# A graph layer with an FFN: GpSimd issues a pair of gathers only when all but the last pair ahead of it have landed in SBUF

### What is the reference?

```python
h = layernorm(x)                                        # per node
agg = segment_sum(h[src], dst, num_segments=6250)       # 106,250 rows gathered and summed
neigh = agg / max(deg, 1)
z = h @ W_self + b_self + neigh @ W_neigh
z = layernorm(z) * gamma + beta
x = x + where(z >= 0, z, alpha * z) + h
y = layernorm(x)
x = x + down(silu(gate(y)) * up(y))                     # ternary weights in groups of 128, FFN width 1408
```

### What does the change do?

Before the first gather of a pair, from the third pair on, GpSimd also waits until the pair before the last one has landed. Each gather adds 16 to its pair's semaphore, so a use of a pair of slots adds 32.

```diff
                     g = b * STEPS + j
                     if g % 2 == 0 and g >= RING:
                         pool.wait_ge(p_used, used_count((g - RING) // 2))
+                    if g % 2 == 0 and g >= 4:
+                        pool.wait_ge(gathered[(g // 2 - 2) % (RING // 2)], 32 * ((g // 2 - 2) // (RING // 2) + 1))
                     gather(g % RING, idx[:, b % 4, j:j + 1], gathered[g % RING // 2])
```

### What did one profiled run look like?

The page is one execution under the profiler, slowest core; times in us unless marked ns, Lnnn a source line. Parts: engine busy times, 40 slices in busy tenths (PEclk is TensorE's granted clock), DMA queues, the critical chain, the costliest instruction groups (busy, mean ns, idle before and its releaser), DMA issues.

```text
span 1591.3 us, 23912 instructions
## 1 busy us (share of the span) xinstructions
PE 1375.9 (86%) x7407; PEld 572.4 (36%) x7408; DVE 1028.0 (65%) x2254; ACT 1162.7 (73%) x2250; POOL 968.1 (61%) x944
## 2 busy tenths in 40 slices
PE   7949997978887998988989899898997979879797
PEld 3425443434432342433434334243332322323343
DVE  8897962646656575665756757657566565664876
ACT  5426750104877888897989888897987979969796
POOL 1672326767776777666777677776767777674000
PEclk9979999988898999999999999999998989989999
DMA  8926938999887898878889888888787787885101
GB/s 299 292 91 174 291 116 303 313 296 312 235 258 204 235 268 230 235 225 230 250 250 246 230 246 265 234 252 234 225 239 217 239 239 223 224 236 147 40 14 39
DMA packets 199792, 353.94 MB, mean 222 GB/s; under 512 B 92380, under 2 KB 94144, under 8 KB 199666
## 3 DMA queue, kind: packets, MB, share of 16 engines
q0 software_dynamic: 70560, 231.27, 51.3%
q1 hardware_dynamic: 129106, 121.15, 25.7%
HBM read 295.79 MB, written 39.62 MB: 211 GB/s over the span
## 4 chain that ended last, share of the span: by engine, by line
PE 41%; ACT 23%; POOL 10%; issue 9%; DVE 8%; DMA 8%; SPq 1%; DVEq 0%; ACTq 0%; POOLq 0%
ACT f_ps L1162 15%; PE f_ps L860 13%; PE f_ps L1067 10%; POOL rows L811 10%; PE f_ps L1068 9%; PE agg_ps L968 7%; DMA rows<-node_table,idx 4%; DMA x1T<-hsx 2%; ACT acc L1172 2%; ACT hT L1187 2%; DVE nmr L1257 2%; ACT hsx L1192 1%; ACT work L1203 1%; ACT yT L1177 1%; ACT hsx L1212 1%
## 5 line engine op out<-in xcount | busy, mean ns | idle before, releaser
L811 POOL DMA_INDIRECT rows<-node_table,idx x882 | 879.3, 997 | 350.8 <-issue 269.5
L1162 ACT ACTIVATE f_ps<-f_ps,ratio 128x512 f32<-128x512 f32 (+2 forms) x1305 | 778.4, 701 | 165.8 <-PE f_ps L1068 164.8
L1067 PE MATMUL f_ps<-x1T,tern 128*128 128x512 f16 (+2 forms) x1144 | 423.1, 374 | 65.4 <-ACT f_ps L1162 28.6
L1068 PE MATMUL f_ps<-x1T,tern 128*128 128x512 f16 (+2 forms) x1144 | 420.4, 371 | 0.0
L968 PE MATMUL agg_ps<-rows,hot 128*32 128x512 f16 x2646 | 182.3, 418 | 68.6 <-DMA rows<-node_table,idx 27.8
L1067 PE MATMUL f_ps<-hT,tern 128*128 128x512 f16 (+2 forms) x572 | 214.9, 378 | 27.5 <-ACT f_ps L1162 23.4
L1067 PEld LDWEIGHTS f_ps<-x1T,tern 128*128 128x128 f16 x1144 | 112.8, 99 | 309.0 <-ACT f_ps L1162 137.9
L1509 DVE SCALAR_TENSOR_TENSOR acc<-f_ps,scl,acc 128x512 f32<-128x512 f32 (+2 forms) x143 | 102.3, 716 | 186.2 <-PE f_ps L1068 135.6
L1068 PE MATMUL f_ps<-hT,tern 128*128 128x512 f16 (+2 forms) x572 | 212.5, 374 | 0.0
L1068 PEld LDWEIGHTS f_ps<-x1T,tern 128*128 128x128 f16 x1144 | 113.8, 99 | 86.3 <-issue 15.1
L968 PEld LDWEIGHTS agg_ps<-rows,hot 128*32 128x32 f16 x2646 | 77.4, 102 | 170.5 <-DMA rows<-node_table,idx 43.3
(11 more groups left out here) (186 smaller groups left out, 1669.4 us busy)
## 6 DMA issues: line engine op xcount, KB each, us to landing
rows<-node_table,idx POOLq DMA_INDIRECT x882
hsx<-own_rows SPq DMA_DIRECT2D x49, 256.0 KB
hsx<-in_x SPq DMA_DIRECT2D x48, 256.0 KB
out_nodes<-work SPq DMA_DIRECT2D x48, 256.0 KB, 3.9
node_table<-work SPq DMA_DIRECT2D x30, 256.0 KB, 4.3
xj<-xnt_rows SPq DMA_DIRECT2D x26, 256.0 KB
acc<-own_rows SPq DMA_DIRECT2D x23, 256.0 KB, 4.9
own_rows<-acc SPq DMA_DIRECT2D x23, 256.0 KB, 6.2
```

What stands on the lines that cost most here:

```text
L811: pool.indirect_dma_start(out=rows[:, at, :], out_offset=None, in_=table[:, :], in_offset=bass.IndirectOffsetOnAxis(ap=of, axis=0)).then_i ...
L1067: pe.matmul(to, lhs, parts[0], start=g == 0, stop=False, skip_group_check=True)
L1068: pe.matmul(to, lhs, parts[1], start=False, stop=True, skip_group_check=True).then_inc(p_ff, 1)
L1162: act.activation(ps, ps, ACT.Copy, scale=ratio[:, w if up else 2, j:j + 1]).then_inc(a_scaled, 1)
```

### How fast was the old version?

| | before |
|---|---|
| median of 3 runs | 1585.46 us (1582.02 to 1597.75) |
| profiled execution, its own time | 1593.07 us |
| its span in the profile | 1591.3 us |
| PE busy | 1375.9 us (86%) |
| ACT busy | 1162.7 us (73%) |
| DVE busy | 1028.0 us (65%) |
| POOL busy | 968.1 us (61%), 879.3 us of it in the 882 gathers of L811 |
| DMA queue of the gathers (q0) | 231.27 MB, 51.3% of 16 engines' span |
| DMA queue of the other transfers (q1) | 121.15 MB, 25.7% |

### Faster or slower?

Run time went up by 13.3%.

The changed kernel takes 1804.56 us (median of 10 runs, 1793.66 to 1809.61), the kernel before 1589.88 us in the runs beside it: 1.1325 times as long by the means of the runs (1802.8 and 1591.9 us), with a 95% interval of 1.1286 to 1.1365.

The account below looks back on a forecast made before the run. GpSimd's gather stream, held by landing times with four gathers in flight, was to bound the kernel: 1.53 us a gather makes 1350 us instead of 1215, so 1585 + 135 = 1720 us, range 1600 to 1880.

Parts of the forecast that it names:

- The stream has about 10% of slack: GpSimd's 882 gathers: 1.38 us each, while GpSimd alone could keep 1.25 us; only 81.3 us are spent waiting for buffers.
- Four gathers take 1.25 us plus the landing time: Gather stream under the added wait: 2.10 us a gather with landing 7.13 us, 1.86 with 6.2, 1.64 with 5.3.
- between direct transfers: Gather landing estimated at 5.3 us, between two rows of direct 256 KB transfers, which land in 3.9 to 6.2 us.
- I take 1.53 us a gather: Gather stream: estimate below 1.64 us for overlapping buffer waits and quicker landings away from transposes; 1350 us, 135 more.
- the formula's 1.64: Gather stream: us a gather with a 5.3 us landing, making the stream 1445 us instead of 1215.
- All of it lies on the path, as the tail stays: Whole kernel: all 135 us added to the gather stream lengthen it, since the tail after the last gather stays.
- The strongest rival: Gather stream: landings of 3.9 us, four gathers in 5.15 us, wait mostly hidden, about 1580 us; chance of within 1% 0.12.
- The landings of 7.13, 10.43 and 11.85 us: Gathers in the old kernel's chain of waits, issue to landing; 7.13 us gives 2.10 us a gather as upper bound.

### Why was the prediction right, and which term was off?

Forecast were 1720 us, slower, and a range of 1600 to 1880; measured were 1804.56 us. Direction and range held, but the cost was forecast as 135 us and measured as about 211 us (0.1325 x 1590).

**The main cause** is that four gathers in flight do not cover the time in which a gather lands and GpSimd takes up the next. Before the change no gather waited for a landing; now 306.3 us of GpSimd's idle time, in 254 pieces, end with one (the ordinary gap of 0.30 us in each), and the stream of 882 gathers went from 1214.9 to 1415.3 us. Running with other depths shows it: with two gathers in flight the kernel takes 2939.75 us, with four 1804.56, with six 1600.97, with ten 1591.57, and before the change (up to 22) 1589.88. The kernels with six and ten have nearly as many added waits as the changed one (438 and 436 against 439) and lose half a per cent and nothing, so the wait as an instruction is not the price; the depth is.

**"The stream has about 10% of slack": near, and it was used up.** The slack was 7%: 81.3 us of waits for buffers in 1214.9 us. The 10% took every issue at the median of 0.946 us, and the mean is 0.997. Of the 81.3 us 12.4 are left. An ordinary turn, in which four gathers are issued, lasts 5.55 us and just fits the old pace of 1.38 us a gather. The loss comes from the turns with a longer landing, up to 7.56 us. The ring of 22 slots took up most of these: before the change TensorE stood idle for 27.8 us before the sums' matmuls until gathers landed, and now for 210.4 us.

**"Four gathers take 1.25 us plus the landing time": right in form, with a term missing and the landing too long.** Between a landing and the start of the next gather pass 0.74 us, and the forecast had nothing for them. The landing time was taken as 5.3 us, between direct transfers, and the completion records of 415 of the 441 pairs give 4.20 us in the mean. The two errors nearly cancelled: 1.25 + 5.3 = 6.55 us forecast, 1.25 + 0.74 + 4.20 = 6.19 us by the records and 6.43 us for the mean turn measured, or 1.64 and 1.61 us a gather. That was luck. With the true landing the same formula gives 1.25 + 4.20 = 5.45 us, or 1.36 us a gather, which is no slower than before; and a replay of the stream with its recorded landings and issue times, in which the next gather starts at the very landing, comes to 1287.6 us, an estimate, 73 us above the old stream and not 200.

**The step that was off in the sum: "I take 1.53 us a gather".** It took 0.11 us off the formula's 1.64, for waits that overlap and for quick stretches. Overlap with buffer waits gives no discount: the length of the new stream is the number of gathers times the new pace, whatever the old one was made of. Quicker landings were there, but not because of the transposes: with these replaced by plain copies the mean landing is 4.18 us instead of 4.20. And what quick landings gave back, the missing 0.74 us took again. At 1415.3 us against the 1350 forecast, the stream holds 65 of the 76 us by which the cost was under-forecast. The other 11 us: the spans of the two profiled executions lie 194.8 us apart and the means of the runs 211, which is 16 us more, and outside the stream 5.6 us were gained.

**"All of it lies on the path, as the tail stays": right.** Outside the stream the kernel had 376.4 us and has 370.8.

**The strongest rival, that a gather with few others ahead lands in 3.9 us, as the quickest direct transfers do, and the kernel takes 1580 us: fell for two reasons.** The median landing was no slower, 3.87 us by the records. But the 0.74 us come on top (1.25 + 0.74 + 3.87 = 5.86 us, already 1.47 us a gather), and it is the mean and not the median that adds up. Its second half, that a shorter queue lets the other transfers through sooner, is without worth: `out_nodes` lands in 3.6 us instead of 3.9, and with ten in flight the kernel is not faster (1.0003, 0.9975 to 1.003).

**The landings of 7.13, 10.43 and 11.85 us were rightly taken as upper bounds only.** They are the three longest of the eight gathers in the chain of waits, which picks those that hurt; the other five took 5.2 to 5.8 us, as these two:

```profile
436.56 5.36 DMA rows<-node_table,idx
...
1231.64 5.19 DMA rows<-node_table,idx
```

The completion records of the same trace, whole for 406 of the 441 pairs, give the second gather 4.42 us in the median and 4.73 us in the mean, with 11.85 us as the longest.

### What carries over to other kernels?

The stream of gathers, with n of them allowed in flight, moved them at about (landing time + wake-up of the issuer, the 0.74 us from a landing to the next start, + 1.25 us from the first to the second gather of a pair) / n each, unless the issuer's own pace or the buffers were slower: with 2 and 4 in flight 2.91 and 1.61 us a gather were measured, and with 6 the stream was at 1.39, near the 1.38 at which issuing, the buffers and the rest of the kernel hold it without any cap. Use the mean landing, not the median, and leave room for long ones: here six in flight, whose issue takes 7.5 us, still cost 0.5%, and ten, whose issue takes 12.5 us, cost nothing that the interval of 0.3% shows. Do not leave the wake-up out: it was 0.74 us a turn, and about 80 of the 200 us by the replay. Take no discount from the sum for waits that the old kernel had, once the new wait alone sets the pace.

### What did the runs show of the hardware?

- A gather of 128 rows of 2 KB lands in no less than 3.1 us from the start of its issue, even with only its partner in flight and the DMA engines 40% busy; an ordinary one takes 3.56 us with four in flight, and one of as many rows and half the bytes 2.72 to 2.87 us. The depth matters little: the second gather of a pair lands in 3.58 us in the median with two in flight, 3.87 with four and 4.42 with up to 22 (over all 441 pairs, 415 and 406 of them). A line through 3.56 and 2.8 us leaves about 2.0 us for no bytes, an estimate, with the issue of 0.95 us in it. The Trainium skill, "DMA: Bandwidth & Descriptors", section "Anatomy of one DMA — SWDGE (gpsimd) path", states a fixed part of about 2.0 us plus bytes at 436 GB/s, which is an estimate of 2.6 us for 256 KB. The fixed part agrees with the line; the part for bytes does not, since 128 KB more cost 0.7 to 0.8 us here and 0.3 us by the page, and the measurement decides.
- From a landing to the start of the next gather GpSimd took 0.74 us (804.86 to 805.60; with two in flight 0.74 us in the median of 440 waits), while between gathers that wait for nothing the gap is 0.30 us. With ten in flight, where the landings waited for came in time, the gap at a wait was 0.3 us too, so only a wait that really holds GpSimd has this price.
- TensorE's granted clock fell with the waits. In the changed kernel it was 0.91 between 700 and 1600 us against 0.97 between 700 and 1400 us before; with two in flight it was 0.70, a mix of the levels 2.4 and 1.2 GHz. In that run TensorE stood idle for 1239.0 us before the sums' matmuls, up to 24.6 us at a time, waiting for gathers, and the median matmul of the sums took 634 ns instead of 379 before. The Trainium skill, "TensorE: Matmul & The Clock Gate", "Part 1: The HAM clock gate", says that the clock is halved by default and that activity releases it, which agrees. The lower clock is a consequence and not the cause: in the changed kernel GpSimd waited only 12.4 us for TensorE in all.
